# Loads issued earlier, a token split moved into the self-attention, and two copying stages removed, in an eight-sublayer kernel

### What does this kernel compute?

```python
x = x + L0_xattn(layernorm(x), ctx)   # self-attention of x, then attention to ctx, both projected
x = x + L0_ffn(layernorm(x))          # 8 gated experts, mixed by a router
x = x + L1_xattn(layernorm(x), ctx)   # one head, width 128
x = x + L1_ffn(layernorm(x))          # 8 experts, best 2, hidden width 64
x = x + L2_xattn(layernorm(x), ctx)   # self-attention + MLP, attention to the normed ctx + MLP
x = x + L2_ffn(layernorm(x))          # best 2 of 8 experts for each batch, then a layernorm
x = x + L3_xattn(layernorm(x), ctx)   # 16 heads of width 64
x = x + L3_ffn(layernorm(x))          # experts that choose their tokens
```

### What does the change do?

- `first_norm` no longer splits the token-wise context and no longer stores it. `self_heads` of L0 does both: GpSimd splits two batches after its head group 1 and two after group 2, and SyncE stores them.
- The first two experts' weights are loaded ahead of the L0 and L1 feed-forwards (`ExpertWeights.load_first`), those of L0 ahead of the loads of `ContextNorm`. The loop in the stage loads experts 2 to 7.
- The L1 attention's twelve context loads are issued before its norm stage.
- The weights behind both L2 attentions are loaded before those attentions, on a semaphore of their own (`later`).
- The two stages that copied x1 to r are gone; `linear` adds its bias to x1 and writes r.
- The weights of the L3 attention are loaded before the L2 feed-forward.

```diff
-def first_norm(nc, name, g, x, xn, xnT, ctxT, tok_in, hi_lo, tok, one, ctx, stored):
+def first_norm(nc, name, g, x, xn, xnT, ctxT, hi_lo, tok, one, ctx, stored):
...
-                for b in range(B):
-                    sp.wait_ge(tok_lo, 2 * b + 2)
-                    sp.dma_start(ctx.tok[b, :, :, :], tok[b][:].bitcast(F32)).then_inc(stored, 16)
...
+def context_tiles(g, sb, ctx):
+    hi_lo = [sb(f"hi_lo{b}", [P, TCE], F32R) for b in range(B)]
+    hi_one = [sb(f"hi_one{b}", [KA, TCE], F32R) for b in range(B)]
+    tok = [sb(f"tok{b}", [P, CT, KV], F32R) for b in range(B)]
+    for b in range(B):
+        g.ctx_in[b].load(hi_lo[b][:].bitcast(F32), ctx.hi_lo[b, :, :])
+        g.ctx_in[b].load(hi_one[b][:].bitcast(F32), ctx.hi_one[b, :, :])
+        g.ctx_in[b].load(tok[b][:].bitcast(F32), ctx.tok[b, :, :, :])
+    return hi_lo, hi_one, tok
...
 # self_heads, SyncE
-                if stored is not None:
+                if tokens is not None:
+                    _, split, dram, stored = tokens
+                    for b in range(B):
+                        sp.wait_ge(tok_low, 2 * b + 2)
+                        sp.dma_start(dram[b, :, :, :], split[b][:].bitcast(F32)).then_inc(stored, 16)
                     sp.wait_ge(stored, 16 * (1 + 3 * B))
...
 # self_heads, GpSimd, after the queries of group gr
+                        if tokens is not None and gr in (1, 2):
+                            raw, split, _, _ = tokens
+                            g.tok_in.ready(pool)
+                            pool.wait_ge(q_done, 8 * gr + 8)
+                            for b in (2 * gr - 2, 2 * gr - 1):
+                                nc.gpsimd.tensor_copy(split[b][:, :, 0:CC], raw[:, b, :, :]).then_inc(tok_high, 1)
+                                pool.wait_ge(tok_high, b + 1)
+                                for to, of in ((slice(KA, 2 * CC), slice(0, CC - 1)), (slice(KV - 1, KV), slice(CC - 1, CC))):
+                                    nc.gpsimd.tensor_tensor(split[b][:, :, to], raw[:, b, :, of], split[b][:, :, of].bitcast(F32),
+                                                            ALU.subtract).then_inc(tok_low, 1)
...
 # linear
-            link(nc.vector.tensor_tensor(dst[:], dst[:], bs[:].rearrange("p (a c) -> p a c", a=1).to_broadcast([P, NT, C]), ALU.add))
+            link(nc.vector.tensor_tensor(dst[:], base[:], bs[:].rearrange("p (a c) -> p a c", a=1).to_broadcast([P, NT, C]), ALU.add))
...
 # experts, SyncE
-                with sp.Fori(0, E // 2) as k:
+                with sp.Fori(0, E // 2 - 1) as k:
                     for u in range(2):
-                        sp.wait_ge(down_mm, k * 4 + 2 * u + 1)
...
+                        sp.wait_ge(down_mm, k * 4 + 2 * u + 5)
+                        w.load(sp, bass.ds(k * 2 + u + 2, 1), u)
...
         def l0_ffn():
-            nc.sync.wait_ge(moments_stored, 16)
             with Space(nc, "l2ctx") as s:
+                we = ExpertWeights(nc, "l0experts", s, l0_w_in, a["l0_w1"], None, a["l0_w2"], 2, P)
+                we.load_first()
+                nc.sync.wait_ge(moments_stored, 16)
                 beside = ContextNorm(nc, g, s, g.ctx2, a["ctxT"], stat, a["l2ctx_gb"])
...
         def l1_attention():
             with Space(nc, "l1a") as s:
                 wc = cross_weights(g, s, "l1cross", a["l1_wc"], C)
+                tiles = context_tiles(g, s, g.ctx)
                 normed("l1a")
...
+                    w_a1 = layer_weights(s1, "l2a1o", "L2_xattn_a1_")
                     self_heads(nc, "l2self", g, ws, xnT, kvn, y, 32, 32 ** -0.5, False)
...
-                with stage(nc, name + "_copy", "copied") as (block, copied):
-                    @block.vector
-                    def _(dve):
-                        nc.vector.tensor_copy(r[:], x1[:]).then_inc(copied, 1)
-                        dve.wait_ge(copied, 1)
...
-                linear(nc, name + "_lin", g, yT, 4, w, r)
+                linear(nc, name + "_lin", g, yT, 4, w, r, x1)
...
         def l2_ffn():
+            l3.wc = context_weights(l3, "l3cross", a, "l3x_", False)
+            l3.w_out, l3.b_out = l3("w_out", [P, 8, C]), l3("b_out", [P, C])
+            load_context_weights(g, l3.wc, a, "l3x_")
+            g.early.load(l3.b_out[:], rows(a["L3_xattn_bo"]))
             normed("l2f")
```

More of the change, by code:

```diff
@@ L334, in first_norm @@
         std, rstd = s2("std", [P, NT]), s2("rstd", [P, NT])
-        with stage(nc, name, "moments", "std_done", "step", "turned", "kept", "made", "set_", "hi_done", "lo_done", "tok_hi", "tok_lo") as (
-                block, moments, std_done, step, turned, kept, made, set_, hi_done, lo_done, tok_hi, tok_lo):
+        with stage(nc, name, "moments", "std_done", "step", "turned", "kept", "made", "set_", "hi_done", "lo_done") as (
+                block, moments, std_done, step, turned, kept, made, set_, hi_done, lo_done):
             @block.sync
@@ L360, in _ @@
                 pool.wait_ge(set_, 1 + 2 * B)
[L361 to L365, removed]
             @block.tensor
@@ L545, in cross_weights, with cross_attention @@
     return ws, wvs
-def cross_attention(nc, name, g, ctx, weights, normT, y, heads, D, scale, add, key_bias, query_bias):
+def context_tiles(g, sb, ctx):
[7 more added lines that the diff above has]
+    return hi_lo, hi_one, tok
+def cross_attention(nc, name, g, tiles, weights, normT, y, heads, D, scale, add, key_bias, query_bias):
     D1 = D + 1
@@ L564, in cross_attention @@
     BY_DVE = [n for n in range(NG) if n not in BY_POOL]
-    NS = 2 if heads > 4 else B
+    NS = B
     WV = C + KA + 1
     with Space(nc, name) as sb:
-        hi_lo = [sb(f"hi_lo{s}", [P, TCE], F32R) for s in range(NS)]
-        hi_one = [sb(f"hi_one{s}", [KA, TCE], F32R) for s in range(NS)]
-        tok = [sb(f"tok{s}", [P, CT, KV], F32R) for s in range(NS)]
+        hi_lo, hi_one, tok = tiles
         ms = sb("m", [C, heads, KA])
@@ L614, in cross_attention @@
             NM = heads // GM
[L616 to L623, removed]
             @block.gpsimd
@@ L664, in scores @@
                             if isinstance(f.h, int) and f.h == 0:
-                                pe.wait_ge(ctx_in[f.b % NS], 48 * (f.b // NS + 1))
+                                g.ctx_in[f.b].ready(pe)
                         after(pe, max_done, f.i * NJ + j - 1)
@@ L1591, in load_self_weights, with self_heads @@
         g.early.load(t[:], rows(a[pre + n]) if n == "bv" else a[pre + n])
-def self_heads(nc, name, g, w, qsrcT, kvsrcT, y, D, scale, causal, stored=None):
+def self_heads(nc, name, g, w, qsrcT, kvsrcT, y, D, scale, causal, tokens=None):
     bands = "mask" in w
@@ L1923, in _, with linear_weights, linear @@
             dve.wait_ge(added, 1)
-def linear_weights(g, sb, name, kc, w, bias):
+def linear_weights(early, sb, name, kc, w, bias):
     ws, bs = sb(name + "_w", [P, kc, C]), sb(name + "_b", [P, C])
[L1929 to L1936, removed]
+    early.load(ws[:], w.rearrange("(k p) c -> p k c", p=P))
+    early.load(bs[:], rows(bias))
+    return ws, bs, early
+def linear(nc, name, g, srcT, kc, weights, dst, base=None):
+    ws, bs, early = weights
+    base = dst if base is None else base
     with stage(nc, name, "product", "step") as (block, product, step):
@@ L1939, in _ @@
         def _(pe):
-            g.early.ready(pe)
+            early.ready(pe)
             for n in range(NT):
@@ L1981, in _, with hidden_weights @@
                 link(nc.vector.tensor_tensor(o, o, g.bank[n][:].rearrange("p (a c) -> p a c", c=C), ALU.add))
-def hidden_weights(g, sb, name, fc, w, bias):
+def hidden_weights(early, sb, name, fc, w, bias):
     ws, bs = sb(name + "_w", [P, fc * P]), sb(name + "_b", [P, fc])
-    g.early.load(ws[:], w)
-    g.early.load(bs[:], bias)
-    return ws, bs
+    early.load(ws[:], w)
+    early.load(bs[:], bias)
+    return ws, bs, early
 def hidden(nc, name, g, srcT, weights, dstT, fc):
-    ws, bs = weights
+    ws, bs, early = weights
     with stage(nc, name, "product", "done") as (block, product, done):
@@ L2007, in _ @@
         def _(act):
-            g.early.ready(act)
+            early.ready(act)
             for n in range(2 * fc):
@@ L2013, in _, with __init__, load, load_first @@
                                      bias=bs[:, f:f + 1]).then_inc(done, 1)
-def experts(nc, name, g, srcT, w1, b1, w2, wts, dst, kind, FC, FP=P, beside=None):
+class ExpertWeights:
+    def __init__(self, nc, name, sb, w_in, w1, b1, w2, FC, FP):
+        self.nc, self.w1, self.b1, self.w2, self.w_in = nc, w1, b1, w2, w_in
+        self.w1s = [sb(f"{name}_w1_{s}", [P, w1.shape[2]]) for s in range(2)]
+        self.w2s = [sb(f"{name}_w2_{s}", [FP, FC * C]) for s in range(2)]
+        self.b1s = [sb(f"{name}_b1_{s}", [FP, FC]) for s in range(2)] if b1 is not None else None
+        self.loads = 2 if b1 is None else 3
+    def load(self, eng, e, u):
+        eng.dma_start(self.w1s[u][:], self.w1[e, :, :].rearrange("a k t -> (a k) t")).then_inc(self.w_in[u], 16)
```

(64 more changed lines are left out.)

28 lines of the change are left out of this document (10 added, 18 removed).

### Where does the old version spend its time?

One profiled execution on the slowest core, in us unless ns is written; L12 is line 12 of the kernel. 1 busy time (PEld: TensorE's weight loads), 2 busy tenths in 40 slices (PEclk: granted clock), 3 DMA queues, 4 the chain that ended last, 5 costly groups with the idle time before them and its releaser, 6 DMA issues. The chain is left out here.

```text
span 2479.3 us, 36053 instructions
## 1 busy us (share of the span) xinstructions
PE 2057.3 (83%) x12541; PEld 1395.8 (56%) x12541; DVE 1436.8 (58%) x3279; ACT 1199.4 (48%) x2500; POOL 1275.8 (51%) x653
## 2 busy tenths in 40 slices
PE   2879999997687648769999999655799999999948
PEld 1646666654456425547777777445565555555436
DVE  3776877772445469556666666133565565566332
ACT  3645777773225227416666666412254454544502
POOL 5416545530724000007999999900087777787810
PEclk9977999998797769879999999867699999999969
DMA  7000000000434026010000000002300101000010
GB/s 246 2 28 14 1 15 1 1 1 22 181 110 155 9 70 144 22 53 1 1 21 1 21 1 1 1 15 71 80 1 1 27 1 27 1 1 0 1 68 9
DMA packets 42834, 88.55 MB, mean 36 GB/s; under 512 B 17337, under 2 KB 25522, under 8 KB 41350
## 3 DMA queue, kind: packets, MB, share of 16 engines
q1 hardware_dynamic: 42661, 86.33, 11.7%
HBM read 58.15 MB, written 15.58 MB: 30 GB/s over the span
## 5 line engine op out<-in xcount | busy, mean ns | idle before, releaser
L1348 POOL TENSOR_TENSOR l3cross_acc<-l3cross_PT,l3cross_acc 128x1024 f32<-128x1024 f32 (+1 forms) x176 | 417.9, 2374 | 71.4 <-ACT l3cross_PT L1513 48.0
L1348 POOL TENSOR_TENSOR l2cross_acc<-l2cross_PT,l2cross_acc 128x1024 f32<-128x1024 f32 (+1 forms) x176 | 419.5, 2384 | 25.2
L1564 DVE TENSOR_REDUCE l3cross_mx<-bank 128x1 f32<-128x400 f32 (+1 forms) x512 | 263.6, 562 | 132.7 <-PE bank L1443 126.9
L1513 ACT ACTIVATE l3cross_PT<-bank 128x512 f32<-128x512 f32 (+1 forms) x416 | 245.2, 599 | 188.2 <-PE bank L1433 177.7
L1564 DVE TENSOR_REDUCE l2cross_mx<-bank 128x1 f32<-128x400 f32 (+1 forms) x512 | 267.2, 566 | 94.3 <-PE bank L1443 88.1
L1158 DVE TENSOR_REDUCE l0cross_mx<-bank 128x1 f32<-128x400 f32 (+1 forms) x512 | 258.6, 567 | 86.3 <-PE bank L1071 85.3
L1513 ACT ACTIVATE l2cross_PT<-bank 128x512 f32<-128x512 f32 (+1 forms) x416 | 245.7, 599 | 115.2 <-PE bank L1433 106.0
L1117 ACT ACTIVATE l0cross_PT<-bank 128x512 f32<-128x512 f32 (+1 forms) x416 | 229.4, 605 | 99.6 <-PE bank L1062 97.7
L1415 PE MATMUL bank<-l3cross_PT,l3cross_raw 128*64 128x512 f32 (+1 forms) x832 | 193.2, 616 | 0.7 <-ACT l3cross_PT L1513 0.7
L1443 PE MATMUL bank<-l3cross_hi_lo,l3cross_Qh 128*128 128x400 f32 (+1 forms) x512 | 179.1, 384 | 13.0 <-DVE l3cross_mx L1564 11.2
L1071 PE MATMUL bank<-l0cross_K,l0cross_Q 128*128 128x400 f32 (+1 forms) x512 | 183.1, 388 | 6.0 <-DVE l0cross_K L1148 3.8
(11 more groups left out here) (543 smaller groups left out, 4002.6 us busy)
## 6 DMA issues: line engine op xcount, KB each, us to landing
l2ctx_mr<-ctx_stat SPq DMA_DIRECT2D x4, 1664.0 KB, 16.3
ctx_tok<-context_tok SPq DMA_DIRECT2D x4, 1248.0 KB
l1cross_tok<-ctx_tok SPq DMA_DIRECT2D x4, 1248.0 KB
l2self_Q<-l2self_HIQ SPq DMA_DIRECT2D x32, 128.0 KB, 2.5
l2self_K<-l2self_HIK SPq DMA_DIRECT2D x32, 128.0 KB, 2.5
ctx_hi_lo<-context_hi_lo SPq DMA_DIRECT2D x4, 801.0 KB
l0cross_hi_lo<-ctx_hi_lo SPq DMA_DIRECT2D x4, 801.0 KB, 4.3
l2ctx_n<-in_ctxT SPq DMA_DIRECT2D x4, 801.0 KB, 12.7
```

The costliest lines, as they stand in the source:

```text
L1348: nc.gpsimd.tensor_tensor(o[0:r, :, :], x, y, ALU.add).then_inc(added, 1)
L1513: nc.scalar.activation(PT[0:r, tile % NP, 2 * hp:2 * hp + 2, :].rearrange("p h q -> p (h q)"), p_st[n % 3][0:r, :], ACT.Exp, scale=scale). ...
L1564: nc.vector.tensor_reduce(mx[u % 2][:, j, a, c:c + 1], p_s[s_at % 3][:, 0:CW[c]], AX.X, ALU.max).then_inc(max_done, 1)
```

### How fast was the old version?

| what | before |
|---|---|
| median of 3 runs | 2487.87 us (2484.53 to 2490.93) |
| the profiled execution | 2481.3 us, span 2479.3 us |
| TensorE (PE) busy | 2057.3 us, 83% |
| VectorE (DVE) busy | 1436.8 us, 58% |
| GpSimd (POOL) busy | 1275.8 us, 51% |
| ScalarE (ACT) busy | 1199.4 us, 48% |
| DMA engines, first of 40 slices | 70% busy, 246 GB/s |
| DMA, mean over the span | 36 GB/s |

### Faster or slower?

Run time went down by 1.2%.

| | before | after |
|---|---|---|
| median of five runs each, us | 2486.54 (2483.82 to 2490.93) | 2456.56 (2454.05 to 2461.97) |
| profiled execution, us | 2481.3 | 2461.97 |

The ratio is 0.9875, with a 95% interval of 0.985 to 0.9899: the kernel is 30 us shorter (25 to 37). The forecast was 2438 us.

A forecast was written before the change was run, and what follows sets the result against it. The prediction took short stages, where TensorE idles waiting for loads, as what the change shortens: 16 + 7 + 5 + 6 + 4.5 + 6.5 + 7 = 52 us, less 2, giving 2438 us, 8 times in 10 between 2426 and 2455.

The forecast's parts named there:

- token split out of the first stage: At the start, four issues storing the token split take SyncE 6.5 us and end last; without them the stage gains 6.5 us.
- first expert weights of L0: L0's experts: of the 18.6 us wait 16 counted, since expert 2's load may still meet the tail of the context norm's traffic.
- context tiles of L1: L1's attention: context loads issued one norm stage earlier, about 7 us, so 7 of the 8.1 us wait counted.
- first expert weights and biases of L1: L1's experts: the wait for their biases was counted to give 5 us.
- weights and copying stages of L2 (6 + 7 - 2): L2: 6 us for weights behind the second attention, 7 for copying stages and norm's columns, 2 back for weights ahead of self-attention's copies.
- weights of L3: Start of L3's attention: the wait for its weights was counted to give 4.5 us.
- four smaller waits: Waits at L1's context, L1's expert biases, behind the second L2 attention and at L3's weights, counted at 7, 5, 6 and 4.5 us.
- took 2 us back: L2 self-attention: 2 us subtracted from the gain for weights that now lie ahead of its own copies.
- an estimated 7 us: Copying stages and the norm's columns that queued behind weights: estimated to give 7 us in all.
- The way to a slower time: GpSimd's split delays the next head group's queries, twelve large loads hold SyncE past the norm stage: about 2500 us; slower: 0.02.

### Why the direction was right and the time 19 us too short

The change makes the kernel 30 us shorter, 2486.5 to 2456.6, because loads that TensorE waited for at the head of short stages land before it asks. Five such waits, 18.6, 8.1, 6.4, 5.4 and 4.9 us before, lost 26 of their 43.4 us, and the first stage ends 6.1 us earlier without the issues of its token stores. The table gives it part by part. The measured figure is how much earlier than in the kernel before an instruction behind the part starts, less what was ahead in front of it. Each part was run alone but L1's expert weights, which were read from the changed kernel:

| part | counted, us | measured, us |
|---|---|---|
| token split out of the first stage | 6.5 | 6.3 |
| first expert weights of L0 | 16 | 7.1 |
| context tiles of L1 | 7 | 5.0 |
| first expert weights and biases of L1 | 5 | 3.5 |
| weights and copying stages of L2 (6 + 7 - 2) | 11 | 6.7 |
| weights of L3 | 4.5 | 0.6 |
| sum | 50 | 29.2 |

The sum of the parts, 29.2, agrees with the 30 of the timed runs (25 to 37). Of L2's 6.7 only 4.1 stand at the places that the change touches, the rest is mostly the same instructions at another clock; without that rest the sum is 26.6, within the interval too. The forecast was 2438 us, in a range of 2426 to 2455; the direction was right, and the 50 us were 21 too many. Four steps failed.

**A wait's row was taken for the price of the load that it names.** The forecast counted 16 of the 18.6 us that TensorE waited for L0's first expert weights, and nearly all of four smaller waits. This is the largest error, some 12.5 us (7.7 at L0, 2.5 in L2, 1.5 in L1, 0.8 in L3). The row says how long TensorE was idle since its own last instruction, and which release came last. For L0's experts the idle of 18.65 us begins when TensorE ends its matmuls in the router. VectorE then chooses the experts, and only then does the experts' stage begin, in which SyncE issues the load. These are VectorE's first and last row there and that issue, in the trace of before:

```profile
626.26 0.23 DVE L2321 COPY l0router_s<-bank 128x64 f32<-128x64 f32 x1 [2.70 <-PE bank L2296]
...
635.14 0.23 DVE L2349 TENSOR_TENSOR wts<-l0router_oh 128x64 f32<-128x64 f32 x1
...
636.46 0.35 SPq L2050 DMA_DIRECT2D l0experts_w<-in_l_w  x1
```

The first expert's matmul starts at 644.79, 8.3 us behind that issue; the rest of the wait is VectorE's 9.1 us and the change of stage. With the weights on chip in time the changed kernel waits 10.34 us, now for VectorE, and in the kernel with these loads alone 10.26. The gain from router to expert is 8.3 and 8.4 us, not 16. The forecast took the wait to lie at the head of the stage with nothing beneath it; VectorE's instructions beneath it stood in the same trace. The same error in small: of the 6.4 us behind the second L2 attention 2.9 is VectorE's last work there and the change of stage, and 3.5 was gained (6 counted); of the 5.4 for L1's biases 1.9 remains, of the 4.9 for L3's weights 1.25.

**Issues were counted as free where they were moved to.** The forecast's sum has no term for the time that SyncE takes to issue the loads where they now stand. No stage begins before every engine has left the one ahead of it, and SyncE leaves when it has issued the stage's loads. The changed kernel puts 13, 14 and 8 loads in front of three short stages; SyncE's last issue there ends at 616.65, 727.9 and 1041.9 us and the stages behind start 0.45, 1.25 and 0.45 us behind it. From the norm, or the linear layer ahead of the addition, to that start it takes 1.7, 1.9 and 2.5 us longer than in the kernel before. With the same loads moved behind the short stages, or into one with more work, all three losses vanish (the idle at the stage heads is 1.25, 1.27 and 0.51 us again, for 2.91, 3.18 and 2.97). The forecast took 2 us back, for weights ahead of the L2 self-attention's own copies, and those did not slow; the loss is 6 us and lies elsewhere. The Trainium skill, page "DMA: Bandwidth & Descriptors", section "Rules for kernel authors", advises to issue a DMA early and to wait for it late, so that its fixed cost overlaps with compute. The trace agrees for the transfers, whose five waits went; the issues themselves, at 0.33 to 1.26 us each, did not overlap where a stage had little else to do.

**Removing one wait uncovered the next.** The forecast counted 4.5 us for L3's weights. L3's first matmul comes 3.7 us sooner with its weights loaded ahead, but its first score then waits 3.07 us for the raw context that it had not waited for before (2.88 with this part alone); 1.0 of the 3.7 is left. And the router of L2 now waits for those early weights, because one counter stands for all early loads: 1.2 us lost in the changed kernel, 0.5 with this part alone.

**A term had no row behind it and was in part counted twice.** The forecast put an estimated 7 us on the two copying stages and on the norm's columns that queued behind weights. With L2's layers changed alone the first copying stage brought 3.1 us. The second had lain within the 6.4 us wait that was already counted, and the columns brought nothing: from the norm to the next layer's matmul it took 7.15 us with them changed, and with them as they were 7.14 to 7.16 in all readings of five kernels but one (7.60).

What held: that the waits sit where they hold up the stage, so that what they lose comes off the end; the tokens of L1, whose wait fell by 7 us as counted, though 2 of them went to the issues; the first stage, 6.3 for 6.5. The way to a slower time that the forecast named, that GpSimd's split would delay the queries and the issues would stretch the stages by more than they gain, was half there: the issues cost 6 us, but behind the two halves of the split GpSimd still waits 8.5 and 8.1 us for ScalarE, so it delays nothing.

What stays open: the 6 us of the issues are shown at their three places, not in the whole time, since the kernel with the loads moved took 2456.1 us (ratio 0.9872, 0.9836 to 0.9907), no different from the changed kernel; its one trace lost 5.6 us in L2's self-attention and 3.4 in L1's experts at a lower granted clock, so it can't settle it. With the token split alone, too, the 6 us stand in the trace and not in the median of ten runs (2487.02 against 2489.89, ratio 0.997 to 1.0017).

### What carries over to other kernels?

A wait's row is a ceiling for what an earlier load can bring, 8.3 us of 18.6 here: look at what the other engines do in that idle time, and count only the part that begins after the last of them is done. When loads are moved ahead of a stage, count their issues in the stage that they are moved to; where all engines meet at a stage's end, a short stage has no room for a dozen of them. After a load has been moved, ask which release comes next at that instruction, and who else waits on the counter that it shares.

### What did the runs show of the hardware that had not been expected?

The same instructions take different times from execution to execution, by more than most parts of this change bring. L3's attention, from its first score to the first matmul of the token-choosing experts, is the same code in all these kernels and took 649.5 to 665.5 us. The stretch in three of them, the changed kernel, L0's expert weights alone and L3's weights alone (columns: the window, its length, busy time of PE, PEld, DVE, ACT and POOL with their instructions, granted clock, DMA share, GB/s):

```profile
1725.80:2386.10 660.30, 611.52 (x2600) 366.00 (x2600) 355.81 (x676) 292.58 (x524) 456.30 (x193) 0.92 0.04 9
```

```profile
1740.90:2406.40 665.50, 616.65 (x2600) 366.38 (x2600) 356.36 (x677) 292.21 (x524) 455.76 (x193) 0.92 0.03 9
```

```profile
1752.70:2402.20 649.50, 600.66 (x2600) 361.84 (x2600) 355.72 (x676) 292.21 (x524) 456.05 (x193) 0.94 0.04 9
```

The other engines' busy times agree within 1 us; TensorE's differ by 16 with a granted clock of 0.92 or 0.94. The kernel before had 652.5 us at 0.94. So the trace of after falls 7.8 us behind in this stretch, by no work of the change. The kernel before ranged from 2477 to 2501 us over 25 runs on one chip.

Short stages show it too: L1's experts begin behind a router and a bias stage in which TensorE stood idle much of the time, and it starts them at a granted clock of 0.50, the lower of its two levels (1.2 GHz), and comes back to 2.4 GHz at different places. L1's first experts with the loads moved, in windows of the same columns:

```profile
814.90:818.50 3.60, 3.58 (x4) 0.75 (x4) 0.00 (x0) 0.68 (x1) 0.00 (x0) 0.50 0.00 0
818.50:822.20 3.70, 3.70 (x17) 3.49 (x16) 1.13 (x4) 0.68 (x1) 0.00 (x0) 0.50 0.00 0
822.20:825.80 3.60, 3.60 (x5) 0.75 (x4) 1.13 (x4) 0.68 (x1) 0.00 (x0) 0.50 0.08 18
828.30:830.20 1.90, 1.90 (x5) 0.47 (x4) 1.57 (x7) 0.68 (x1) 0.00 (x0) 1.00 0.08 17
```

Four 512-column matmuls take 3.6 us at a granted clock of 0.50 and 1.9 at 1.00. Two such groups and the sixteen 128-column matmuls between them ran slow here, and part of the next sixteen; in the changed kernel only the first group did (3.50 us, then 1.93). That is 3.4 us lost in one short stage, as much as a part of the change. The Trainium skill, page "TensorE: Matmul & The Clock Gate", section "What's actually happening", says that the lower level is the default and that activity releases the engine from it; these rows agree in the order, the lower level first and the higher one behind it.
